# Five reorderings in a single-core gated attention and FP4 feed-forward kernel

## The diff under test

The load of the gate weights is issued by ScalarE before it normalises the first chunk, not after the second half of the query weights. The second chunk is normalised by ScalarE, between the second and the third of its four output steps, and no more by VectorE. GpSimd's second filling of `spread` comes after its first `q_low` steps. In chunks 1 and 3 the transpose and the small product of the weight maximum come at maxima 2 and 4, not before maximum 0 and at 2, and use bank 7. In the last chunk the first eight maxima go round four banks, not two, and the transposing DMA of a feed-forward tile is issued before the second half of the residual load. In the last tile ScalarE takes its first silu ahead of two of the casts of the tile before, and `h_abs` and silu keep a new order.

```diff
--- before.py
+++ after.py
@@ -230,7 +230,7 @@
             return bank[6 + w.slot % 2]
 
         def max_bank(i, n):
-            return bank[2 + n % (2 if i == last else 4)]
+            return bank[2 + n % (2 if i == last and n >= 8 else 4)]
 
         def blocked(ap):
             return ap.rearrange("p (b e) -> p b e", e=BLK)
@@ -374,9 +374,9 @@
                     residual(i, 0)
                     if i >= 1:
                         store(i - 1, 3)
-                    residual(i, 1)
                     if i >= last - 1:
                         tiles.transposed(sp, 0, i - last + 1, i - last + 1)
+                    residual(i, 1)
 
                 sp.wait_ge(s["k_h"], 1)
                 sp.wait_ge(s["const_ok"], 1)
@@ -456,7 +456,6 @@
                 pool.wait_ge(s["fac_ok"], 3)
                 pool.wait_ge(s["k_h"], 1)
                 g.tensor_tensor(kl, kf, kh, ALU.subtract).then_inc(s["k_l"], 1)
-                spread_weights(1)
 
                 def normalised(i):
                     pool.wait_ge(s["shift_ok"], i + 1)
@@ -585,6 +584,7 @@
                 q_low(0, 1)
                 q_low(0, 2)
                 q_low(0, 3)
+                spread_weights(1)
                 for i in range(NCH):
                     body(i)
 
@@ -690,7 +690,7 @@
 
                     p = i % 2
                     t, hg = divmod(n, HG)
-                    if i == last and n >= 2:
+                    if i == last and n >= 10:
                         pe.wait_ge(s["m_red"], TC * HG * i + n - 1)
                     elif n >= 4:
                         pe.wait_ge(s["m_red"], TC * HG * i + n - 3)
@@ -715,10 +715,8 @@
                     if hg == 0:
                         pe.wait_ge(s["rdx_ok"], i + 1)
                         pe.wait_ge(s["of_ok"], HG * (i + 1))
-                        if i == 0:
-                            pe.wait_ge(s["mx_rd"], 4)
-                        if i == 2:
-                            pe.wait_ge(s["mx_rd"], 5)
+                    if hg == 1 and i in (0, 2):
+                        pe.wait_ge(s["mx_rd"], 4 + i // 2)
                     if hg >= 2:
                         pe.wait_ge(s["on_ok"], HG * i + hg - 1)
                     for t in range(TC):
@@ -812,15 +810,15 @@
                             q_product(1, 4, 16)
                         else:
                             q_product(i + 1, 0, 16)
-                        if i in (1, 3):
-                            pe.wait_ge(s["of_ok"], HG * i)
-                            maxima_across(4 + i // 2, bank[6], w_max[:, i // 2:i // 2 + 1])
                         if i == 0:
                             pe.wait_ge(s["ks_dma"], 16 * 3 * G)
                     pe.wait_ge(qs_dma[i % 2], STACK * (i // 2 + 1))
                     for n in range(TC * HG):
                         if i in (1, 3) and n == 2:
-                            maxima_everywhere(4 + i // 2, bank[6], 1)
+                            pe.wait_ge(s["rd_ok"], i)
+                            maxima_across(4 + i // 2, bank[7], w_max[:, i // 2:i // 2 + 1])
+                        if i in (1, 3) and n == 4:
+                            maxima_everywhere(4 + i // 2, bank[7], 1)
                         max_scores(i, n)
                         if i < last:
                             if i >= 1:
@@ -921,19 +919,24 @@
                 c.then_inc(s["kf_ok"], 1)
                 act.wait_ge(s["kf_ok"], 1)
                 a.copy(kh, kf).then_inc(s["k_h"], 1)
+                act.dma_start(gu_raw[:, 0, :, :], w_gate.rearrange("(t p) n -> p t n", p=P)).then_inc(ld_raw[0], 16)
 
                 def wq_high(c):
                     a.activation(wqh[:, :, c], wq_raw[:, :, c], ACT.Copy, scale=cwq).then_inc(s["wsplit_h"], 1)
 
-                act.wait_ge(s["shift_ok"], 1)
-                for t in range(TC):
-                    a.activation(xc[:, t, :], xc[:, t, :], ACT.Identity, bias=shift[:, t:t + 1], scale=rstd[:, t:t + 1]
-                                 ).then_inc(s["xn_ok"], 1)
+                def normalised(i):
+                    act.wait_ge(s["shift_ok"], i + 1)
+                    if i == 1:
+                        act.wait_ge(s["xt_ps"], KT)
+                    for t in range(TC):
+                        a.activation(xc[:, t, :], (x_next if i == 1 else xc)[:, t, :], ACT.Identity, bias=shift[:, t:t + 1],
+                                     scale=rstd[:, t:t + 1]).then_inc(s["xn_ok"], 1)
+
+                normalised(0)
                 act.wait_ge(s["fac_ok"], 2)
                 wq_high(wq_halves[0])
                 x_high(0)
                 wq_high(wq_halves[1])
-                act.dma_start(gu_raw[:, 0, :, :], w_gate.rearrange("(t p) n -> p t n", p=P)).then_inc(ld_raw[0], 16)
                 act.wait_ge(s["ld_g"], 32)
                 a.activation(tg, gates[:, 0:1], ACT.Tanh)
                 a.activation(ffn_gate_t, gates[:, 1:2], ACT.Tanh).then_inc(s["tanh_ok"], 1)
@@ -1084,6 +1087,8 @@
                 act.wait_ge(s["fac_ok"], 3)
                 for mt in range(KT):
                     q_out(0, mt)
+                    if mt == 1:
+                        normalised(1)
                 for i in range(NCH):
                     body(i)
 
@@ -1132,10 +1137,8 @@
 
                 def normalise(i):
                     dve.wait_ge(s["shift_ok"], i + 1)
-                    if i == 1:
-                        dve.wait_ge(s["xt_ps"], KT)
                     for t in range(TC):
-                        d.tensor_scalar(xc[:, t, :], (x_next if i == 1 else xc)[:, t, :], rstd[:, t:t + 1], shift[:, t:t + 1],
+                        d.tensor_scalar(xc[:, t, :], xc[:, t, :], rstd[:, t:t + 1], shift[:, t:t + 1],
                                         ALU.mult, ALU.add).then_inc(s["xn_ok"], 1)
 
                 def sums(i):
@@ -1252,12 +1255,12 @@
                     if i == 3:
                         down_maxima(3)
                         down_maximum()
-                    if i in (1, 3):
-                        maxima_diagonal(4 + i // 2, bank[6], 1)
                     for n in range(TC * HG):
                         maximum(i, n)
+                        if i in (1, 3) and n == 1:
+                            maxima_diagonal(4 + i // 2, bank[7], 1)
                         if i in (1, 3) and n == 4:
-                            maxima_read(4 + i // 2, bank[6], w_all[:, i // 2:i // 2 + 1])
+                            maxima_read(4 + i // 2, bank[7], w_all[:, i // 2:i // 2 + 1])
                         if i >= 1 and n in (6, 7, 9, 10):
                             o_norm(i - 1, (6, 7, 9, 10).index(n))
                         if i == last and n == 13:
@@ -1385,7 +1388,6 @@
                 moments(1)
                 stats(1)
                 wq_low(2, wq_halves[1])
-                normalise(1)
                 dve.wait_ge(s["ld_v"], 32)
                 d.tensor_reduce(mx[:, 7:8], wv_raw, AX.XY, ALU.max, apply_absolute_value=True)
                 dve.wait_ge(s["ld_wo"], 16)
@@ -1866,6 +1868,18 @@
             a.activation(hm[:, 0:WIDE[c]], hb[p][:, e:f], ACT.Abs, scale=GRID).then_inc(s["hm_ok"], 1)
 
         def body(j, p, i):
+            if i == last:
+                h_high(*prev(j, p), i - 1, 0)
+                act.wait_ge(s["h_ok"], count(*prev(j, p), NC, NC))
+                silu(act, j, p, i, 0)
+                h_high(*prev(j, p), i - 1, 1)
+                h_high(*prev(j, p), i - 1, 2)
+                h_abs(j, p, i, 0)
+                silu(act, j, p, i, 1)
+                h_abs(j, p, i, 1)
+                silu(act, j, p, i, 2)
+                h_abs(j, p, i, 2)
+                return
             if i >= 1:
                 for c in range(NC):
                     h_high(*prev(j, p), i - 1, c)
@@ -1880,12 +1894,10 @@
                 h_abs(j, p, i, 2)
                 return
             silu(act, j, p, i, 0)
-            if i < last:
-                tiles.magnitude(act, *nxt(j, p), i + 1)
+            tiles.magnitude(act, *nxt(j, p), i + 1)
             h_abs(j, p, i, 0)
             silu(act, j, p, i, 1)
-            if i < last:
-                tiles.high(act, *nxt(j, p), i + 1)
+            tiles.high(act, *nxt(j, p), i + 1)
             h_abs(j, p, i, 1)
             if i + 2 <= last:
                 tiles.centred(act, j + 1, p, i + 2)
```

## The computation

```python
x = x + tanh(g_xattn) * attention(layernorm(x), ctx, ctx, Wq, bq, Wk, bk, Wv, bv, Wo, bo)   # 16 heads of 32
x = x + tanh(g_ffn) * ffn(layernorm(x))

def fp4_quant_dequant(x):            # blocks of 16 along the last axis
    scale = maximum(max(abs(xb)) / 6.0, 1e-12)
    idx = searchsorted(_MID, abs(xb / scale))
    return _GRID[idx] * sign(xb) * scale

def ffn(x):                          # every matrix is rounded by fp4_quant_dequant before its product
    h = silu(fp4_linear(x, w_gate)) * fp4_linear(x, w_up)
    return fp4_linear(h, w_down)
```

## Baseline

| what | value |
|---|---|
| time, median of 3 runs | 1067.47 us (1066.61 to 1070.19) |
| the profiled execution: time, span | 1071.03 us, 1069.2 us |
| TensorE busy | 1035.2 us, 97% of the span |
| VectorE busy | 919.9 us, 86% |
| ScalarE, GpSimd busy | 452.2 us (42%), 538.7 us (50%) |
| TensorE busy from 440 to 1020 us | 580 of 580 us |
| the second chunk normalised on VectorE (L1138 x4) | 31.31 to 35.71 us |
| the first chunk normalised on ScalarE (L930 x4) | 2.93 us |
| one feed-forward product group (L1767 x4) in the last chunk, later | 1.03 us |

### One profiled run, no edit

How to read it: one execution, slowest core, us unless ns; L and a number is a source line. 1 busy time by engine, 2 the same in 40 slices (tenths; PEclk the granted TensorE clock), 3 DMA queues, 4 the chain that set the end, 5 groups by cost and what they waited for, 6 DMA issues and landing times.

```text
span 1069.2 us, 18548 instructions
## 1 busy us (share of the span) xinstructions
PE 1035.2 (97%) x6416; PEld 517.2 (48%) x6416; DVE 919.9 (86%) x1962; ACT 452.2 (42%) x750; POOL 538.7 (50%) x587
## 2 busy tenths in 40 slices
PE   6899999999998999999999999999999999999997
PEld 4455545555454444444444444444444444444443
DVE  6789999898886689998999899989998999899973
ACT  4554665666664533333333333333333333333331
POOL 7365486696674244445435443544354435443532
PEclk9899999999998999999999999999999999999999
DMA  8947776877785734334233423342324232423232
GB/s 264 281 119 248 184 195 156 207 193 181 196 202 144 222 81 94 96 76 93 70 92 77 93 68 94 76 94 70 92 77 92 68 94 76 93 70 92 68 83 57
DMA packets 229404, 131.77 MB, mean 123 GB/s; under 512 B 179037, under 2 KB 196201, under 8 KB 229098
## 3 DMA queue, kind: packets, MB, share of 16 engines
q1 hardware_dynamic: 225106, 124.56, 46.1%
q10 hardware_dynamic: 4248, 6.56, 1.9%
HBM read 57.42 MB, written 19.66 MB: 72 GB/s over the span
## 4 chain that ended last, share of the span: by engine, by line
PE 82%; DVE 7%; POOL 3%; DMA 3%; ACT 2%; issue 1%; SPq 1%; ACTq 0%; DVEq 0%; POOLq 0%
PE bank L1767 42%; PE bank L1813 21%; PE bank L754 5%; PE bank L670 4%; PE bank L782 2%; PE bank L703 2%; PE bank L788 2%; PE bank L768 1%; POOL ohl L473 1%; DVE xc L1138 1%; PE bank L648 1%; DVE nm L1151 1%; DMA xc<-in_x_dram 1%; DVE w_unit L1218 1%; POOL ql L469 1%
## 5 line engine op out<-in xcount | busy, mean ns | idle before, releaser
L1767 PE MATMUL bank<-gate_up,qf 128*128 128x512 f16 (+1 forms) x2304 | 466.3, 363 | 0.9 <-DMA qf<-xhl 0.9
L1767 PEld LDWEIGHTS bank<-gate_up,qf 128*128 128x128 f16 x2304 | 225.2, 98 | 233.0 <-issue 2.9
L1813 PE MATMUL bank<-down_w,h_across 128*128 128x512 f16 x1056 | 234.6, 381 | 3.8 <-DMA h_across<-h_parts 3.0
L1813 PEld LDWEIGHTS bank<-down_w,h_across 128*128 128x128 f16 x1056 | 103.6, 98 | 126.7 <-issue 5.4
L1725 POOL TENSOR_TENSOR h<-h,hsn 128x512 f32<-128x512 f32 (+1 forms) x96 | 93.2, 985 | 141.4 <-DVE hsn L1955 141.4
L1866 ACT ACTIVATE bank<-h 128x512 f32<-128x512 f32 (+1 forms) x96 | 54.3, 566 | 233.0 <-DVE h L1925 229.1
L1733 POOL TENSOR_TENSOR h_parts<-h,h_parts 128x512 f16<-128x512 f32 (+1 forms) x96 | 101.8, 1074 | 0.0
L1857 ACT CAST h_parts<-h 128x512 f16<-128x512 f32 (+1 forms) x96 | 55.9, 583 | 102.0 <-POOL h L1725 102.0
L1151 DVE TENSOR_REDUCE nm<-bank 128x4 f32<-128x512 f32 x128 | 82.8, 685 | 14.8 <-PE bank L703 14.5
L1548 POOL TENSOR_TENSOR xc<-xc,xs 128x512 f32<-128x512 f32 x32 | 33.9, 1059 | 109.9 <-DVE xc L1543 109.9
L1905 DVE TENSOR_TENSOR h<-sg,bank 128x512 f32<-128x512 f32 (+1 forms) x96 | 61.1, 636 | 29.5 <-ACT sg L1846 29.4
(11 more groups left out here) (205 smaller groups left out, 1591.8 us busy)
## 6 DMA issues: line engine op xcount, KB each, us to landing
qs<-qh SPq DMA_DIRECT2D x64, 128.0 KB
xr<-in_x_dram SPq DMA_DIRECT2D x16, 512.0 KB, 4.5
x_after_attention<-xr SPq DMA_DIRECT2D x32, 256.0 KB, 2.9
xc<-x_after_attention SPq DMA_DIRECT2D x32, 256.0 KB, 3.0
yr<-x_after_attention SPq DMA_DIRECT2D x32, 256.0 KB, 3.0
out_dram<-yr SPq DMA_DIRECT2D x32, 256.0 KB, 2.0
xc<-in_x_dram SPq DMA_DIRECT2D x6, 1024.0 KB, 5.2
qs<-ql SPq DMA_DIRECT2D x28, 128.0 KB
```

The lines of the kernel that those rows point to most:

```text
L1767: m = nc.tensor.matmul(bank[banks_of(i, c)[half]][:, 0:WIDE[c]], xt[:, a, :], w[:, kt, col:col + WIDE[c]], start=k == 0, stop=k == 3 * KT - 1)
L1813: m = mm(out_bank(i)[:], across(ft, h, i), w[:, ft, :], start=ft == 0 and n == 0, stop=ft == FT - 1 and n == 2)
```

## Measured

Faster: a run takes 0.78% less time than it did.

| | before | after |
|---|---|---|
| time, median of 4 runs | 1067.83 us (1066.61 to 1070.19) | 1060.26 us (1059.13 to 1060.93) |
| ratio after to before | | 0.9922, 95% interval 0.9905 to 0.9939 |
| the profiled execution: time, span | 1071.03 us, 1069.2 us | 1059.13 us, 1057.3 us |
| TensorE busy | 1035.2 us | 1030.3 us |

The forecast was 1059.5 us, in a range of 1056.5 to 1064.0. The two profiled executions lie at the slow end of the one kernel and the fast end of the other, so their spans differ by 11.9 us where the medians differ by 7.6. The traces show which stretch changed; how much is better read from the ratios of the experiments.

What follows compares the result with a forecast made beforehand. TensorE has no idle time in the long feed-forward stretch, so its idle time and low clock elsewhere count; -4.3 - 4.0 - 0.7 + 1.0 = -8.0 gives 1059.5 us, range 1056.5 to 1064.0.

Steps and rivals of the forecast that it cites:

- Last chunk: Last chunk: four banks and the earlier DMA leave about 0.7 of 2.3 us idle, clock holds: -1.6 and -2.7, together -4.3 us.
- the DMA's wait lowers the clock: Last chunk: first feed-forward product waits for the transposing DMA after 1.45 us gaps; then clock 0.50 for some 5 us.
- Last tile: Last tile: first silu about 2.6 us sooner, most of the 2.97 us wait before the final product goes; together -4.0 us.
- The clock's share: Last tile: the clock of 0.50 around 1058, following the wait before the final product, is worth 1.3 us.
- Chunk 3: Chunk 3: the 1.4 us wait for the weight maximum goes, VectorE, busy in the maxima, gives half back: -0.7 us.
- Start: Start: normalisation ends 1.5 us sooner, but two ScalarE output steps and the copies into qs come 1.7 us later: +1.0 us.

## Looking back

### Why the prediction was right in its sum and wrong at the start

The main cause of the measured gain is that TensorE idles less at two places, ahead of the first feed-forward products in the last chunk (0.60 us and not 2.34) and ahead of the last tile's output products (1.38 us and not 2.97), and that in the traces the low clock behind either idle time is gone. Put alone into the kernel before, each of these parts gave a ratio of 0.9975, about 2.7 us each of the 8.3 us that the ratio of 0.9922 makes. The start's part alone (the gate load issued sooner, the second chunk normalised by ScalarE, the second filling of `spread` later) gave 0.9976. The move of the weight maxima was not run alone.

- **Last chunk, forecast -4.3 us: right in the traces, open in the timed runs.** The forecast was that the earlier DMA and the four banks leave 0.7 of 2.3 us of idle time and that the clock holds. The trace after has 0.60 us and a clock of 1.00, and the stretch went from 22.34 to 17.35 us. The four traces that keep the old order have 21.7 to 22.6 us, the two with the new one 17.26 and 17.35. Idle time gave 1.7 us (2.34 to 0.60) and the clock 3.2, forecast 1.6 and 2.7: the clock was low for nearly 7 us, not for some 5. With only the DMA moved the stretch took 18.49 us, with only the four banks 19.72; both executions kept the full clock, so how the gain divides between the two edits is open. The step that the DMA's wait lowers the clock is in doubt: in one trace with the old order the clock fell behind the gaps of 1.44 us at the maxima, before that wait began. The timed gain of both edits, put alone into the kernel before, is 2.7 us (interval 0.9 to 4.5 us). One execution with only the four banks kept the full clock behind 2.98 us of idle time, so the low clock need not come in every execution; that the median therefore holds less of it than a trace that has it is likely, and not shown.
- **Last tile, forecast -4.0 us: the mechanism right, one term too large.** ScalarE's first silu of the last tile was to start 2.6 us sooner and came 2.7 us sooner (5.43 and not 8.09 us behind the start of its product group). But the wait ahead of the last products, forecast to lose 2.7 of its 2.97 us, fell only to 1.38 us: VectorE's chain now runs beside GpSimd's last two subtractions for the tile before, where an instruction of 0.24 us takes 1.05 and one of 0.18 takes 0.45. The clock's share, forecast 1.3 us, was 1.5 (8.78 to 7.28 us). Together 3.1 us in the trace, 2.7 timed (interval 0.5 to 4.8).
- **Chunk 3, forecast -0.7 us: too small.** The forecast was that the wait of 1.4 us for the weight maximum goes and VectorE gives half back. All seven traces with the maximum in its old place have this wait, and take 42.64 to 42.88 us from the transpose of chunk 2 to that of chunk 3; the kernel after has no such wait and takes 41.46. So 1.2 to 1.4 us stayed gained.
- **Start, forecast +1.0 us: wrong in sign.** The failed step was that the DMA copies into `qs`, the queries as the maxima read them, set the start of chunk 0's maxima and with it the rest; ScalarE's later output steps were to delay them. They were issued later, as forecast (the last at 42.8 instead of 41.4 us), but the first maximum came sooner (46.41 instead of 49.05 us), and it matters little when it comes: over the six traces with an unchanged start (one of them with the load of chunk 2 and the load of the up weights held back behind the copies) it came anywhere from 44.29 to 49.05 us. With these two loads held back it came at 44.76 us and the transpose behind the last maximum at 59.82, in the kernel before at 49.05 and 60.56. In the kernel before, the profile's chain does run through the wait for the copies:

```profile
45.92 3.13 issue
49.05 0.38 PE bank L703 x4
```

But TensorE takes the maxima of chunk 0 in turn with the query product of chunk 1, and ScalarE's first output step of that product does not start before 51.09 us there, 2 us behind the landing of the copies that it also waits for. It comes behind ScalarE's work on the output weights (`woh` first) and starts 5.95 or 5.96 us behind the start of `woh` in every one of the eight traces. In the kernel before, `woh` waits for a factor from VectorE, which had 4.4 us of normalisation ahead of it:

```profile
45.13 2.00 ACT L1001 ACTIVATE woh<-qs,small 128x2048 f16<-128x2048 f32 x1 [6.07 <-DVE small L1403]
```

Between the normalisation's start and `woh` lay 13.82 us in four traces with the normalisation on VectorE, 12.9 in the two others, and 12.32 and 12.24 us in the two with it on ScalarE. So the gain is 0.6 to 1.6 us there. In the four slower ones TensorE idles while it waits for VectorE's pieces, one every 1.1 us (busy 4.4 of the 6 us from 30 to 36), and the clock is low behind that; on ScalarE a piece comes every 0.73 us, and the clock was 1.00 from 30 to 39 us both times. Window of this stretch in the kernel before, and then in the kernel after:

```profile
36.00:39.00 3.00, 3.00 (x14) 2.57 (x13) 3.00 (x3) 2.28 (x4) 0.73 (x1) 0.53 0.98 199
```

```profile
36.00:39.00 3.00, 3.00 (x11) 1.20 (x9) 1.03 (x2) 3.00 (x7) 2.62 (x4) 1.00 0.28 55
```

The chain of waits of the kernel after shows what holds `woh` now:

```profile
31.87 1.12 ACT xc L932 x2
...
37.46 1.44 ACT xth L912 x3
...
41.34 1.46 ACTq L1000
...
42.84 1.30 ACTq L1001
...
44.19 2.01 ACT woh L1004
```

The chain is ScalarE's own: normalisation, casts, the issues of four copies and of the up weights' load. The copies' landing is not on it.

The rest of the start's 2.14 us is the clock again. From `woh` to the transpose of chunk 0's maxima a trace takes either 14.2 us (four traces, both with the new start among them) or 15.4 to 15.7 us (four, the kernel before among them), by whether the clock is low behind ScalarE's first output step; in the kernel after it is low too, but mostly earlier, where TensorE would wait anyway. This is not the change's doing: two of the four fast ones have the old start. With the start's part alone the trace has 3.8 us less up to the same transpose, and then a clock of 0.50 from 64 to 70 us, which gives 2.6 us back by the next chunk's transpose; its span is no shorter than that of the kernel before (1069.5 and 1069.2 us), though the medians differ by 2.1 us. By the transpose of chunk 1 the two traces with the new start are at 95.99 and 96.96 us, the six with the old one at 96.47 to 98.47. So the sign of the start's gain rests on the timed interval, whose end is close to 1, and on the chain; its size is not settled.

The sum of -8.0 us met the measured -7.6 because these misses cancel for the most part, and that is luck: the start's forecast loss of 1 us was a gain of some 2 us as timed, chunk 3 gave 0.6 us more than forecast, and the last chunk and tile, forecast at 8.3 us together, were timed at 5.4.

### What to carry to other kernels

Short waits of TensorE ahead of a long run of products are worth more than their length where the granted clock falls behind them: here waits of 2.3 and 3.0 us had 3.2 and 1.5 us of slower products behind them. Look for what stands ahead of the awaited DMA or activation in its engine's program: moving a single DMA issue took 0.9 us of waiting away, and moving a silu 1.6. And before a late transfer is called the bound, look at other executions: here the work that needed it started anywhere within 4.8 us, and the transpose behind it moved by 1.7 us at most.

### What the runs showed of the hardware

- **The same wait does not always lower the clock.** The last 33 products stood behind a wait of 2.96 to 2.98 us in six executions. In five of them they took 8.62 to 8.97 us, in one 7.28. In the last chunk, idle time of 2.34 to 2.96 us, split into four waits, went with a clock of 0.50 in all four traces of the old order, and 0.60 and 2.38 us in one trace did not. The Trainium skill (TensorE: Matmul & The Clock Gate, What's actually happening) says that the monitor of TensorE's activity runs freely and does not start anew with the kernel, so that a transition depends on where the work falls in it; these executions are consistent with that and do not prove it.
- **The clock goes with the spread of the times.** Of 54 executions of the kernel before on two chips, the 23 with a mean granted clock of 0.990 or less took 1069.0 to 1077.1 us (median 1070.6), the 19 with 0.994 or more 1065.8 to 1070.5 (median 1068.0). One profile is therefore a poor measure of a gain of a few us.
- **A small VectorE instruction can wait out a GpSimd instruction.** A `tensor_scalar` over 128x32 took 1.06 us beside a GpSimd `tensor_tensor` and 0.24 us without. GpSimd's instruction ran from 1036.95 to 1038.11 us, VectorE's from 1037.08 to 1038.14. The Trainium skill (SBUF — State Buffer, SBUF: two separate sides) describes a port pair that the two engines lock against each other for a whole instruction; the trace agrees for this instruction, while the reciprocal beside GpSimd's next one kept its 0.35 us.
- **The issue of one load took 0.38 to 1.35 us of the issuing engine.** The up load's issue on ScalarE took 0.38 us when it was held back behind the work on the output weights, 0.72 to 0.94 us in three traces right behind the copies' issues, and 1.22 to 1.35 us in the four where SyncE issued the chunk's load in the same moment (in the kernel after at 42.84 and 42.87 us). Two queues that issue at once do not make it by themselves: the gate load's issue took 0.39 us at 22.72 in the kernel before, while SyncE was issuing copies. In the kernel after the up load's issue ended at 44.14, and `woh`, whose factor was ready at 43.70, started at 44.19.
